# Label side in float32 products, first key blocks by GpSimd, and a new order of the work

## The edit

The products of the key side (key sums, key features, keys, values) take unsplit float32 operands, one pass each instead of two or three. GpSimd makes the key blocks of batch 0 by multiplying the keys with a table of ones and zeros (eight columns more in `const`); the blocks of the other batches stay DMAs, batch 1's issued earlier. The order of the steps changes on every engine, ahead of the first turn and in the turns. The own features are still added by eight products with the rounded identity per batch. The diff is cut: declarations, semaphores and the shorter last turns are left out.

```diff
...
@@ -405,23 +406,23 @@
             sp.dma_start(late[:], dram["wmod"]).then_inc(s_wmod, 16)
             load_x(0)
             load_adj(1)
+            sp.wait_ge(vo_copied, 1)
+            copies_of_values(0)
             sp.wait_ge(kbd_cleared, 1)
             sp.wait_ge(kh_copied, D * KT)
-            key_blocks(0)
-            sp.wait_ge(vo_copied, 1)
-            copies_of_values(0)
+            key_blocks(1)
             sp.wait_ge(vo_stored, 16)
             value_rows(0, 1, vo_first)
-            sp.wait_ge(low["wk"], 1)
+            sp.wait_ge(kh_ready, D)
             sp.wait_ge(low["wq"], 1)
             load("w1")
-            sp.wait_ge(low["wout"], 1)
-            sp.wait_ge(cond_ready, 1)
+            sp.wait_ge(low["wself"], 1)
+            sp.wait_ge(skv_ready, 1)
+            sp.wait_ge(vo_ready, B // GB)
             load("w2")
             sp.wait_ge(vo_copied, B // GB)
             for b in range(1, B):
                 copies_of_values(b)
-            key_blocks(1)
             load_xT(2)
             sp.wait_ge(vo_stored, 16 * B)
...
 
+            def key_blocks(u):
+
+                pool.wait_ge(s_const, 16)
+                pool.wait_ge(kh_copied, D * KT)
+                own = const[:, C_HEAD:C_HEAD + HB].unsqueeze(1).unsqueeze(3).broadcast_to([P, D * KT, HB, M])
+                pool.tensor_tensor(kbd[:, u].rearrange("p d k h m -> p (d k) h m"),
+                                   kh[:, :, u * M:(u + 1) * M].unsqueeze(2).broadcast_to([P, D * KT, HB, M]), own,
+                                   ALU.mult).then_inc(own_blocks, 1)
+
             def value_blocks(u):
...
@@ -531,23 +541,23 @@
 
             def turn(un, ua, ub, uc):
                 take_mlp_params(ub)
+                take_s5_params(ub)
                 label_weights(ua)
-                value_blocks(ua)
-                take_s5_params(ub)
                 take_gate(uc)
                 rstd_of(ub, 0)
                 skip_term(ub)
                 probabilities(ua, 0)
+                value_blocks(ua)
                 probabilities(ua, 1)
+                rstd_of(ub, 1)
                 if un is not None:
                     x_parts(un)
-                rstd_of(ub, 1)
...
@@ -617,21 +627,22 @@
             angles()
             step_sizes()
             label_weights(0)
+            key_blocks(0)
+            input_scales()
             label_weights(1)
             value_blocks(0)
             probabilities(0, 0)
             probabilities(0, 1)
-            input_scales()
+            take_mlp_params(0)
+            rstd_of(0, 0)
             take_s5_params(0)
-            rstd_of(0, 0)
+            low_part("w2")
             skip_term(0)
+            probabilities(1, 0)
+            value_blocks(1)
+            probabilities(1, 1)
             x_parts(2)
-            value_blocks(1)
-            probabilities(1, 0)
-            low_part("w2")
-            probabilities(1, 1)
             rstd_of(0, 1)
-            take_mlp_params(0)
             all_turns(pool, turn, turn_bc, turn_c)
 
...
@@ -724,29 +736,29 @@
             def turn(un, ua, ub, uc):
                 features_high(ua)
                 gelus(uc, 0)
-                queries(ua, 0)
                 gelus(uc, 1)
                 s5_input(ub)
+                queries(ua, 0)
                 queries(ua, 1)
+                additive(ua)
                 gelus(uc, 2)
-                additive(ua)
+                if un is not None:
+                    label_float(un)
                 keep_y2(uc)
                 gelus(uc, 3)
+                exponentials(ua, 0)
+                exponentials(ua, 1)
+                load_gelu_table(ub)
+                transposed(ua, 0)
+                mlp_output(uc)
+                transposed(ua, 1)
                 if un is not None:
                     tokens_high(un)
-                exponentials(ua, 0)
-                exponentials(ua, 1)
-                transposed(ua, 0)
-                transposed(ua, 1)
-                mlp_output(uc)
                 mlp_input(ub)
-                if un is not None:
-                    label_float(un)
...
+            act.dma_start(wselfq[:], dram["wselfq"]).then_inc(s_wselfq, 16)
+            act.dma_start(cri[:], dram["c_ri"]).then_inc(s_cri, 16)
+            high_part("wself")
             act.dma_start(small[:], dram["small"]).then_inc(s_small, 16)
-            act.dma_start(rows[:], dram["rows"]).then_inc(s_rows, 16)
-            act.dma_start(cri[:], dram["c_ri"]).then_inc(s_cri, 16)
-            act.dma_start(condT[:], dram["condT"]).then_inc(s_cond, 16)
-            act.dma_start(wselfq[:], dram["wselfq"]).then_inc(s_wselfq, 16)
             tokens_high(0)
+            act.dma_start(bout_rows[:], dram["bout"].broadcast_to([GR, D * F])).then_inc(s_bout, 16)
             act.dma_start(bri[:], dram["b_ri"]).then_inc(s_bri, 16)
-            act.dma_start(lbias[:], dram["lbias"].broadcast_to([P, L + 1])).then_inc(s_small, 16)
-            high_part("wself")
-            high_part("xkv")
-            high_part("wq")
-            label_float(0)
-            high_part("wk")
-            own_keys_high()
-            act.dma_start(bout_rows[:], dram["bout"].broadcast_to([GR, D * F])).then_inc(s_bout, 16)
-            high_part("wout")
-            features_high(0)
-            tokens_high(1)
+            own_keys()
             keys(0)
             keys(1)
+            features_high(0)
+            high_part("wq")
+            tokens_high(1)
+            label_float(0)
+            turn_tables()
             queries(0, 0)
             label_float(1)
+            additive(0)
             queries(0, 1)
-            additive(0)
             exponentials(0, 0)
+            exponentials(0, 1)
             features_high(1)
-            exponentials(0, 1)
             high_part("w1")
             transposed(0, 0)
-            turn_tables()
             transposed(0, 1)
             additive(1)
+            high_part("w2")
             queries(1, 0)
+            s5_weights()
             queries(1, 1)
-            s5_weights()
+            s5_input(0)
             tokens_high(2)
-            s5_input(0)
             exponentials(1, 0)
             exponentials(1, 1)
             transposed(1, 0)
-            high_part("w2")
+            transposed(1, 1)
+            label_float(2)
+            mlp_input(0)
             load_gelu_table(0)
-            transposed(1, 1)
-            mlp_input(0)
-            label_float(2)
             all_turns(act, turn, turn_bc, turn_c)
...
+                if t == 0 and u == 0:
+                    pe.wait_ge(own_blocks, 1)
                 if t == 0:
-                    pe.wait_ge(kbd_ready[u % 2], 16 * HB * (u // 2 + 1))
+                    waited(pe, kbd_ready[u % 2], 16 * HB * ((u + 1) // 2))
                     pe.wait_ge(q_copied, D * KT * (u + 1))
                     pe.wait_ge(addt_copied, u + 1)
...
@@ -1046,30 +1061,30 @@
             def turn(un, ua, ub, uc):
                 rowsums(ua)
                 features(ua)
+                mlp_up(uc, 0)
                 condition_part(ua)
-                mlp_up(uc, 0)
                 mlp_up(uc, 1)
                 queries(ua, 0)
+                ln_transposes(ub, 0)
                 queries(ua, 1)
-                ln_transposes(ub, 0)
+                additive(ua)
+                s5_in(ub)
                 mlp_up(uc, 2)
-                s5_in(ub)
-                additive(ua)
+                scores(ua, 0)
                 mlp_up(uc, 3)
-                scores(ua, 0)
                 scores(ua, 1)
                 s5_out(ub)
                 mlp_down(uc, 0, ua)
+                mlp_down(uc, 1, ua)
+                mlp_down(uc, 2, ua)
                 s5_transposes(ub)
-                mlp_down(uc, 1, ua)
+                prob_transposes(ua, 0)
                 own_features(ua)
-                mlp_down(uc, 2, ua)
-                prob_transposes(ua, 0)
                 mlp_down(uc, 3, ua)
                 prob_transposes(ua, 1)
                 attend(ua, 0)
+                ln_transposes(ub, 1)
                 attend(ua, 1)
-                ln_transposes(ub, 1)
                 mlp_transposes(uc)
...
@@ -1120,21 +1135,17 @@
 
             def key_sums():
                 pe.wait_ge(cleared, 1)
-                pe.wait_ge(high["xkv"], 1)
-                pe.wait_ge(low["xkv"], 1)
+                pe.wait_ge(loaded["xkv"], 16)
                 for k in range(KT):
-                    for part in (xkv_h, xkv_l):
-                        last = pe.matmul(bank(B7, KV), ones_r[:], part[:, k], start=k == 0 and part is xkv_h,
-                                         stop=k == KT - 1 and part is xkv_l)
+                    last = pe.matmul(bank(B7, KV), f32(ones_r[:]), xkv[:, k], start=k == 0, stop=k == KT - 1)
                 last.then_inc(kv_sums, 1)
 
             def key_features():
-                pe.wait_ge(high["wself"], 1)
-                pe.wait_ge(low["wself"], 1)
```

(180 more changed lines are left out.)

8 lines of the change are left out of this document (2 added, 6 removed).

## The computation

```python
# attention, per batch; kv = the first 20 rows
self_feat = concat(v, q_exp) @ W_self.T + b_self
for d in range(2):
    A = (adj, adj.T)[d][:, :20, :]                   # 11 labels
    vb = A @ w_bias + b_bias                         # label bias
    qh = self_feat @ Wq[d].T + bq[d]                 # 16 heads of 16
    kh = kv @ Wk[d].T + bk[d]
    w = softmax(where(A.sum(-1) > 0, qh . kh / 4, NEG) + vb)
    output += einsum(w, kv, Wout[d]) + bout[d]
x = v + relu(self_feat + output)
# state-space layer and MLP, modulated by the condition
y = x + gate_a * s5(ln(x) * (1 + scale_a) + shift_a)
h = gelu(modulated(ln(y)) @ W1 + b1)                 # 256 -> 1024
y = y + gate_ff * (h @ W2 + b2)                      # 1024 -> 256
```

## Where the time went without the edit

| what | us |
|---|---|
| median of 3 executions | 302.15 (300.68 to 302.76) |
| the profiled execution | 301.81 |
| its span in the profile | 300.0 |
| TensorE busy | 257.1 (86%) |
| VectorE busy | 204.6 (68%) |
| ScalarE busy | 164.8 (55%) |
| GpSimd busy | 115.2 (38%) |

### Profiler output for the unedited kernel

One profiled execution on the slowest core, in us unless ns is written; L12 is line 12 of the kernel. 1 busy time (PEld: TensorE's weight loads), 2 busy tenths in 40 slices (PEclk: granted clock), 3 DMA queues, 4 the chain that ended last, 5 costly groups with the idle time before them and its releaser, 6 DMA issues.

```text
span 300.0 us, 5172 instructions
## 1 busy us (share of the span) xinstructions
PE 257.1 (86%) x1902; PEld 241.3 (80%) x1902; DVE 204.6 (68%) x432; ACT 164.8 (55%) x303; POOL 115.2 (38%) x190
## 2 busy tenths in 40 slices
PE   0797898294599999999999999999999999886795
PEld 0595798283399898989898989898989898886694
DVE  1646369657666895699669867976797589649330
ACT  1635045253247818872886388538953893573381
POOL 5782034433945154506440753076207711430100
PEclk9999999877769999999999999999999999999999
DMA  6991396394003002400320032014000200010011
GB/s 213 399 384 40 76 298 224 117 275 135 2 0 102 2 0 58 115 0 2 94 79 1 21 101 55 0 37 129 6 2 0 73 1 2 1 37 0 0 37 35
DMA packets 22043, 23.68 MB, mean 79 GB/s; under 512 B 12721, under 2 KB 17330, under 8 KB 21634
## 3 DMA queue, kind: packets, MB, share of 16 engines
q1 hardware_dynamic: 21056, 22.38, 24.4%
q10 hardware_dynamic: 962, 0.98, 1.0%
HBM read 18.30 MB, written 4.72 MB: 77 GB/s over the span
## 4 chain that ended last, share of the span: by engine, by line
PE 54%; DVE 16%; SPq 12%; ACT 6%; DMA 5%; issue 3%; POOL 3%; ACTq 0%; POOLq 0%
PE ps L844 12%; PE ps L845 11%; PE ps L846 11%; SPq L368 5%; PE ps L961 5%; PE ps L932 3%; SPq L381 3%; SPq L375 3%; PE ps L974 2%; PE ps L983 2%; ACT mt L693 2%; DMA xT<-in_xT 2%; DVE bu L1306 2%; DVE bu L1316 2%; DMA vo_rows<-vo 2%
## 5 line engine op out<-in xcount | busy, mean ns | idle before, releaser
L492 POOL TENSOR_TENSOR soft<-soft,srec 128x640 f32<-128x640 f32 x16 | 23.0, 1457 | 67.6 <-DVE srec L1271 67.5
L844 PE MATMUL ps<-gl_h,w_h 128*128 128x256 f32 x128 | 38.3, 300 | 2.9 <-DVE soft L1263 2.3
L844 PE MATMUL ps<-m_h,w_h 128*128 128x256 f32 x128 | 37.6, 294 | 2.3 <-DVE m_l L1338 2.3
L846 PE MATMUL ps<-gl_h,w_l 128*128 128x256 f32 x128 | 36.1, 282 | 0.0
L845 PE MATMUL ps<-gl_l,w_h 128*128 128x256 f32 x128 | 36.1, 282 | 0.0
L846 PE MATMUL ps<-m_h,w_l 128*128 128x256 f32 x128 | 36.1, 282 | 0.0
L845 PE MATMUL ps<-m_l,w_h 128*128 128x256 f32 x128 | 36.0, 281 | 0.0
L1343 DVE TENSOR_TENSOR gl_l<-late,gl_h 128x512 fp32r<-128x512 f32 x32 | 23.3, 731 | 13.8 <-ACT gl_h L709 13.8
L674 ACT ACTIVATE pT<-ps 128x640 f32<-128x640 f32 x16 | 11.3, 705 | 37.7 <-PE ps L932 37.7
L706 ACT ACTIVATE late<-ps,small 128x256 f32<-128x256 f32 x64 | 26.9, 476 | 3.4 <-PE ps L846 2.9
L844 PEld LDWEIGHTS ps<-gl_h,w_h 128*128 128x128 f32 x128 | 24.3, 190 | 5.3 <-DVE soft L1263 4.3
(11 more groups left out here) (228 smaller groups left out, 748.4 us busy)
## 6 DMA issues: line engine op xcount, KB each, us to landing
adj<-in_adj SPq DMA_DIRECT2D x8, 440.0 KB, 3.5
vo<-ln SPq DMA_DIRECT2D x8, 320.0 KB
xT<-in_xT SPq DMA_DIRECT2D x8, 256.0 KB, 2.8
late<-in_wmod SPq DMA_DIRECT2D x1, 2048.0 KB, 11.2
x<-in_x SPq DMA_DIRECT2D x8, 256.0 KB, 3.9
stage<-in_w SPq DMA_DIRECT2D x2, 1024.0 KB, 6.7
out<-res SPq DMA_DIRECT2D x8, 256.0 KB, 3.8
vo_rows<-vo SPq DMA_DIRECT2D x4, 392.0 KB, 4.8
```

Source lines behind the costliest of these rows:

```text
L492: pool.tensor_tensor(soft[:, t], soft[:, t], srec[:, t].unsqueeze(2).broadcast_to([P, D * H, M]), ALU.mult).then_inc(probs_ready, 1)
L844: pe.matmul(out, wh, xh, start=first, stop=False, skip_group_check=True)
L846: return pe.matmul(out, wl, xh, start=False, stop=last, skip_group_check=True)
```

## A guess before measuring

Before the first full turn the chain through SyncE's queue and the value rows was taken to bound the kernel, afterwards TensorE. The terms summed as 302 - 8 - 6 - 1 - 3 = 284 us, range 277 to 293.

## Timing with the edit

Change in run time: -5.3%.

The changed kernel took 285.37 us (median of four executions, 284.28 to 286.71), the kernel before 301.41 us beside it (four executions, 300.29 to 302.76). The ratio is 0.9468, with a 95% interval from 0.9407 to 0.9529: 16 us less. The profiled execution took 285.57 us, with a span of 283.8 us against 300.0.

A forecast was written before the change was run, and what follows sets the result against it.

The forecast's parts named there:

- 15 us were expected of the start: Ahead of the first full turn: 8 us from earlier value rows, 6 from w2's early split, 1 from the clock.
- Value rows some 12 us earlier, 8 us of it in the chain: Start, SyncE's queue: rows land some 12 us earlier, shortening the chain by about 8 us before other TensorE work binds.
- The label side in float32: 0: Key-side products at the start: unsplit float32 has fewer but slower passes, so no gain, 0 us.
- w2 split early: 6 us off the chain: GpSimd at the start: splitting w2 before batch 1's probabilities takes most of 1.81 + 4.51 us off the chain, 6 us.
- A fuller TensorE holds its clock: 1 us: TensorE: with less waiting it holds its granted clock a little better, 1 us.
- 0.4 us of each of seven turns: 3 us: Full turns: at most about 1 us of each 30 is idle; TensorE's new order saves 0.4 us a turn, 3 us.
- two moves of TensorE: In the turns: first MLP product ahead of the condition product, last normalization transposes ahead of half the attention; 3 us.
- The way to a slower kernel: Turns: new order makes TensorE wait for softmax or a ScalarE table load, 3 us each, 306 us; slower by over 1%: 0.03.

## Looking back

### Why the prediction was right, and where its terms missed

The forecast was 284 us, in a range of 277 to 293, with 0.92 on faster by over 1%. Measured were 285.37 us against 301.41. The sum came out well by luck, because its errors cancelled: 15 us were expected of the start and 3 us of the turns. The traces of the two kernels show 10.4 and 5.8; with the old turns behind the new start the kernel took 293.58 us, which makes it 8.1 and 8.2 by the medians.

**The main cause.** There are two, of about equal size. Ahead of the first full turn the kernel was bound by a chain through keys, SyncE's queue and GpSimd, not by TensorE's work, and the change shortened it: batch 1's attention reached VectorE's addition at 75.78 us instead of 86.17. With the turns of every engine put back to their old order this start alone took the kernel from 301.70 to 293.58 us. The new order of the turns gave the rest, 293.58 to 285.37 us: TensorE no longer waits in each turn for VectorE's mask and softmax shift, and a turn takes 27.93 us instead of 29.10.

Three parts of the start, each undone alone, cost most of its gain: the key blocks of batch 0 returned to eight DMAs and batch 1's behind the values' copies, 6.2 us (291.52 us); the label side in split operands again, 4.9 us (290.24 us); the late split of w2, 6.9 us (292.27 us, 3.7 by its profiled execution). Together that is 18.0 us for a gain of about 8, so they don't add. What one of them brings to the kernel before by itself was not run, nor was the rest of the start's new order.

**"Value rows some 12 us earlier, 8 us of it in the chain."** The direction was right, the step was not. After the change the queue could not issue the value rows of batches 1 to 7 before 53.72 us, against 58.20 before: 4.5 us earlier and not 12, because it first waits until all copies of the values have landed, and these landed at 53.7. In the kernel before, GpSimd waited only 1.3 us for these rows; its long wait, 10.2 us, was for batch 0's, and after the change it was 0.9 us. With the old queue order in the changed kernel GpSimd waited 4.3 us for batch 0's rows, TensorE waited 5.2 us for batch 1's key blocks, and these took 11.9 us to issue instead of 6.3. So the queue's new order paid by the values' copy of batch 0 and the key blocks of batch 1, which both leave earlier.

**"The label side in float32: 0."** This step failed. I counted the passes and not the chain behind them. With split operands the last key came at 24.27 us instead of 19.90, all issues of the queue behind it moved by 4.4 us, and the kernel took 290.24 us, 4.9 more. About 1 us of the 4.4 is a first load that landed later in that trace. The rest lies between the load and the keys, where the split adds steps of ScalarE and VectorE and where TensorE's products ran at their slow step until 22.2 us; how it divides between these was not separated.

**"w2 split early: 6 us off the chain."** Right in direction and roughly in size: with the split late again the kernel took 6.9 us more by the medians and 3.7 by the profiled execution, and in its chain 1.81 + 4.50 us of the split stand ahead of batch 1's probabilities. What the forecast lacked is the price of the new place, where the operation holds up VectorE. The first normalization took 3.20 us beside GpSimd's 4.50 us operation and 0.73 us without it. Giving the values a buffer of their own, so that this normalization could start earlier, changed nothing (286.26 us): it then stood behind the same operation for 5.02 us.

**"A fuller TensorE holds its clock: 1 us."** Not measured by itself. From batch 0's addition to batch 1's the mean granted clock was 0.72 before and 0.82 after. TensorE was busy only 17.13 of 29.05 us there, but some of its products lie in the chain: ten of them took 2.48 us in the kernel before and 1.37 us in the changed one. How much of this reached the end was not separated.

**"0.4 us of each of seven turns: 3 us."** Mis-sized and for a partly wrong reason. Five turns gave 1.17 us each, and the order of all turns is worth 8.2 us by the medians. The old order made TensorE wait 0.6 us a turn for the condition's mask and 0.5 us for the softmax shift, and the new one has neither wait. I named two moves of TensorE as the cause. They pay only together with the other engines' new order: on the old turns, the two moves alone made the kernel slower (297.88 us against 293.58); on the new turns, taking them out cost 16.4 us, all that the change had gained (301.76 us). The traces point to VectorE, though no run changed its order alone. Its new order moves the label counts from ahead of the second normalization to ahead of the mask. The transposes can then come early and the mask comes late, and the first MLP product in front of the condition product hides that.

**The way to a slower kernel** was a turn that waits 3 us for the softmax or a table load in its new place, priced at 306 us (its own terms give 302 - 15 + 21 = 308). It did not happen: the changed kernel has no long wait of TensorE from 95 to 230 us. A wait of another kind came when the order was mixed: with the first MLP product of a turn put back behind the condition product, TensorE waited 1.0 us a turn for VectorE's mask (293.64 us), and with the transposes put back as well 2.1 us (301.76 us).

### What to carry to other kernels

In a kernel of several in-order engines, an order is one object: judge a move by what every other engine has in front of the matching step, and don't expect half of a reordering to give half of its gain: here it was worse than none, both ways. A long GpSimd operation, moved off the critical path, should be looked for again beside VectorE: here up to its whole 4.5 us stood in front of a 0.4 us operation. When a chain names a DMA, ask what the operation behind it would have waited for next, before giving it a buffer.

### What the runs showed of the hardware that was not expected

VectorE's normalization stood still beside GpSimd's subtraction (the rest of w2, 4.50 us) in all eight kernels in which the two met, and the pair of normalizations always ended 0.46 to 0.48 us after it. The pair took 3.20 us in the changed kernel, 2.12, 3.41 and 5.02 us with the old turns, with the old queue and with the values in a buffer of their own, and 0.73 us in the two kernels where GpSimd subtracted later.

TensorE began at its lower level although the view of windows gives a granted clock of 1.00 from 10 to 20 us in both kernels. The timeline of TensorE, kernel before:

```profile
17.94 0.41 PE L844 MATMUL ps<-x_h,wself_h 128*128 128x256 f32 x1
18.15 0.41 PE L845 MATMUL ps<-x_l,wself_h 128*128 128x256 f32 x1
```

and the same products of the kernel after:

```profile
17.04 0.28 PE L853 MATMUL ps<-x_h,wself_h 128*128 128x256 f32 x1
17.15 0.28 PE L854 MATMUL ps<-x_l,wself_h 128*128 128x256 f32 x1
```

The starts lie 0.21 us apart before (256 columns at 1.2 GHz) and 0.11 to 0.12 us after. In the kernel before, the products ran at the slow step until 19.8 us, after a start at 8.34 us and a wait of 0.71 us at 13.9; in the changed kernel TensorE started at 7.35 us, had no such wait, and the step was the fast one from 16.8 us on. With the label side split again it was slow until 22.2 us. The moment is not fixed by the kernel: in seven others with the changed kernel's list of products there, the first product started between 7.33 and 8.59 us and the fast step was first seen between 14.5 and 18.5 us. The steps of the products show the level where the clock's column does not.
